# Attention outputs regrouped by transfers instead of TensorE transposes, with two output products and two weight loads in other places

## The chip, the cores and the metric

The kernel runs on one core of one Trainium2 chip. The metric is device time in microseconds for one execution, as the median of the runs of one session. A core has a matmul engine (TensorE), two elementwise engines (VectorE, ScalarE), a general one (GpSimd) and a queue engine (SyncE, in the profile SP) that here issues all transfers.

## The reference

Two blocks run one after the other on 4 sequences of 512 tokens with 256 features. The first is attention with 16 heads of 16 features and an MLP, the second a state space layer and an MLP, and each norm is modulated by a conditioning vector. The change touches the attention of the first block:

```python
q = (xn @ wq + bq).reshape(B, S, H, hd).transpose(0, 2, 1, 3)   # k and v likewise
scores = jnp.einsum('bhqd,bhkd->bhqk', q, k) / math.sqrt(hd)
attn = jax.nn.softmax(scores, axis=-1)
out = jnp.einsum('bhqk,bhkd->bhqd', attn, v)
out = out.transpose(0, 2, 1, 3).reshape(B, S, D)
x = residual + (out @ wo + bo)
...
h = jax.nn.gelu(xn @ w1 + b1, approximate=False)
x = residual + (h @ w2 + b2)
```

## The kernel before

Each engine has its own program, and semaphores tie them together. Attention runs in frames, one per sequence (first, two middle ones, last), and a frame has 16 steps. In a step TensorE computes scores for the row maxima of a head pair (VectorE reduces them, L1104), scores less the maxima for four heads and one key tile, six steps behind (ScalarE takes the exponential, L897), and the product with the values, seven steps behind. The value product of a quad of four heads goes into one bank (PV): each head has 32 of its rows, first 16 rows of values, then 16 equal rows that hold the sum of the exponentials.

Besides that a step may hold turns. `turns_of` lists them, and all of them go through one bank, MISC, one after the other: the turn's TensorE part waits until the turn before it has been read out of the bank (`misc_free`). The first turn of a step stands between its two halves, further ones behind the values. The turns are LT (transposition of the normalised input), Q, K and V (projections), MX (the row maxima transposed), and four that finish the attention of the sequence before:

- OT, once per quad: ScalarE copies PV to OR (L950), TensorE transposes it in four pieces (L1366), VectorE takes the reciprocal of the sums (L1083) and multiplies the values by it into OTK (L1085);
- OB, twice: TensorE transposes OTK back in four pieces (L1370), ScalarE copies it to OF (L872);
- WO, twice: the product of OF with the output weights, added to X by VectorE (L1091).

SP issues everything in program order: the row maxima to the stacks (`negmax`, L443), the stacks of Q and K (`stacks`, L421 and L427), the weights. An issue waits for its semaphore and holds up all that stands behind it.

After the last frame comes the tail frame: the rest of the last attention, with the norm of sequence 0 in front of the first MLP. The MLP runs in frames as well, one per sequence and block. Per tile of 128 hidden features (8 of them) it has an up product, two ScalarE activations (L905, L912), a residue on VectorE (`lo_of`, L1111; fp32 is split in two parts of fewer bits), and two tiles later a down product. W2 of the first block is loaded to WRAW (L485) and split by VectorE (L1108, L1111) ahead of the first residue. The first MLP frame carries the turns left of the last attention (`tail_slot`, `tail_hook`). At its end VectorE splits the next norm, adds the down product to X (`residual`, L1238) and takes the statistics for the state space layer.

Of the kernel before, what the change touches and what calls it, by code (L numbers as in the profile page):

```python
# [25 lines left out]
P = 128  # L26
# [33 lines left out]
def turns_of(kind):  # L60

    first, last, tail = kind == "first", kind == "last", kind == "tail"
    steps = {s: [] for s in range(16)}
    if first:
        steps[0] += [("V", 0, 0)]
        steps[1] += [("V", 0, 1), ("Q", 0, 1)]
        steps[2] += [("K", 0, 1)]
    else:
        steps[0] += [("MX", -1, 3)]
    if not (last or tail):  # L70
        steps[2] += [("LT", 1, 0)]
# [24 lines left out]
    return steps  # L96
# [38 lines left out]
def cond_seq_kernel(nc, x, vecs, cond, wmod, bgate, wqkv, bv, wo, bo, w1_0, w2_0, b2_0,  # L135
                    b_st, b_sw, c_st, w1_1, w2_1, b2_1, out):
    ctx = ExitStack()
    with ctx:
# [39 lines left out]
        RC = sb("RC", [P, 16])  # L178
# [14 lines left out]
        OTK = AO[:, 4096:5120].rearrange("p (t n) -> p t n", t=TT)  # L193
# [91 lines left out]
        rc_ready = sem("rc_ready")  # L285
# [115 lines left out]
        def _(sp):  # L401
# [43 lines left out]

            def frame(b, kind):
# [35 lines left out]


            sp.wait_ge(ffn["w1_lo"], W_CHUNKS)
            sp.dma_start(WRAW[:, :], w2_0).then_inc(s_w2raw, 16)  # L485
            sp.wait_ge(pv_done, 16 * B)
            sp.dma_start(B2_0, b2_0.partition_broadcast(P)).then_inc(s_s5raw, 16)
            sp.dma_start(B2_1, b2_1.partition_broadcast(P)).then_inc(s_s5raw, 16)
            for dst, src in ((B_ST, b_st), (B_SW, b_sw), (C_ST, c_st)):
                sp.dma_start(dst, src).then_inc(s_s5raw, 16)  # L490
# [28 lines left out]
        def _(pool):  # L519
# [37 lines left out]
            g.memset(VA[:, :, :, :, HD:2 * HD].rearrange("p o t h d -> p (o t h) d"), 1.0).then_inc(const_ready, 1)  # L557
# [9 lines left out]
            def va_fill(o):  # L567

                for tt in range(TT):
                    op = g.tensor_copy(VA[:, o, tt, :, 0:HD],  # L570
                                       VS[:, tt, o * P:(o + 1) * P].rearrange("p (h d) -> p h d", h=8))
                op.then_inc(va_ready, 1)
# [245 lines left out]
            def ffn_frame(f, layer, with_s5, with_next, next_s5):  # L818
                if with_s5:
                    ln_rstd_pool(pool, norm_s5(f))  # L820
                    gated_weights(f - 1)
                else:

                    alone(pool, ln_xhat, f + (LN_FFN + 1 + B * layer))
                if isinstance(f, int) and f == 0:
                    pool.wait_ge(s_s5raw, 16 * 5)
                if not with_s5:
                    output_bias(f, layer)
                if with_next:
                    ln_rstd_pool(pool, norm_next(f, with_s5))  # L830
                if with_s5:
                    alone(pool, s5["xn_ready"], 2 * f)
                    output_bias(f, layer)
                if isinstance(f, int) and f == 0:
                    pool.wait_ge(misc_free, ALL_TURNS)
                    state_inputs()
# [5 lines left out]
        def _(act):  # L842
# [5 lines left out]
            def turn(t, what, b, i):  # L848
# [21 lines left out]
                if what == "OB":  # L870
                    act.wait_ge(misc_full, t + 1)
                    a.activation(OF[:, i, :], at_bank, ACT.Copy).then_inc(misc_free, 1)  # L872
# [50 lines left out]
            def frame(b, kind):  # L923
                turns = numbered(b, kind)
                for s in range(16 if kind != "tail" else LAG + 1):
# [19 lines left out]
                    if (kind != "first" or done >= 0) and (kind != "tail" or done < 0) and done % 4 == 3:  # L945
                        q = (done // 4) % 4
                        act.wait_ge(pv_done, 16 * b + (done + 1))
                        if kind == "first":
                            act.wait_ge(gate_ready, len(GATES))
                        a.activation(OR[:, q % 2, :], PV, ACT.Copy).then_inc(pv_evac, 1)  # L950
# [9 lines left out]

            TAIL = numbered(B, "tail")

            def tail_hook(ft):

                for one in TAIL[LAG + 1 + ft] if ft < 5 else []:
                    turn(*one)
# [18 lines left out]
            def ffn_frame(f, layer, with_s5, with_next, next_s5):  # L985
# [3 lines left out]
                for ft in range(FT):  # L989
                    if not (isinstance(f, int) and f == 0 and ft == 0):  # L990
                        hidden(f, layer, ft)
                    if isinstance(f, int) and f == 0:
                        tail_hook(ft)
# [29 lines left out]
                if isinstance(f, int) and f == 0:  # L1023

                    act.wait_ge(s5["bb_t"], 1)
                    a.activation(BBT, MISC[:, 0:D], ACT.Copy).then_inc(s5["bbt"], 1)
                    act.wait_ge(s5["bbt"], 1)
                    a.activation(WB[:, 0, :, :], BBT.rearrange("p (k n) -> p k n", k=KT), ACT.Copy)\
                        .then_inc(s5["wb_hi"], 1)
# [5 lines left out]
        def _(dve):  # L1035
# [21 lines left out]
            def turn(t, what, b, i):  # L1057
# [22 lines left out]
                if what == "OT":  # L1080

                    o = at_bank.rearrange("p (t j c) -> p t j c", t=TT, j=4)
                    v.reciprocal(RC[:, :].rearrange("p (t j) -> p t j", t=TT), o[:, :, :, HD]).then_inc(rc_ready, 1)  # L1083
                    dve.wait_ge(rc_ready, QUADS * b + (i + 1))
                    v.tensor_tensor(OTK[:, :, 64 * i:64 * i + 64].rearrange("p t (j d) -> p t j d", j=4),  # L1085
                                    o[:, :, :, 0:HD],
                                    RC[:, :].rearrange("p (t j) -> p t j", t=TT).unsqueeze(3)
                                    .to_broadcast([P, TT, 4, HD]), ALU.mult).then_inc(misc_free, 1)
# [11 lines left out]
            def row_max(b, s, half):  # L1100
# [4 lines left out]
                             PS1[:, 2 * half:2 * half + 2, :], AX_X).then_inc(s1_free, 1)  # L1105

# [78 lines left out]
            def tail_hook(ft):  # L1185

                for one in TAIL[LAG + 1 + ft] if ft < 5 else []:
                    turn(*one)
                if ft == 5:
                    dve.wait_ge(misc_free, ALL_TURNS)  # L1190
# [49 lines left out]
            def ffn_frame(f, layer, with_s5, with_next, next_s5):  # L1240
# [40 lines left out]
                if isinstance(f, int) and f == 0:  # L1281
                    dve.wait_ge(s5["wb_hi"], 1)
# [8 lines left out]
        def _(pe):  # L1291
# [47 lines left out]
            def turn(t, what, b, i):  # L1339
# [23 lines left out]
                if what == "OT":  # L1363
                    pe.wait_ge(pv_evac, QUADS * b + (i + 1))
                    for qt in range(TT):
                        op = nc.tensor.transpose(at_bank[:, qt * P:(qt + 1) * P], OR[:, i % 2, qt * P:(qt + 1) * P],  # L1366
                                                 IDENT[:, :])
                if what == "OB":
                    for qt in range(TT):
                        op = nc.tensor.transpose(at_bank[:, qt * P:(qt + 1) * P], OTK[:, qt, i * P:(i + 1) * P],  # L1370
                                                 IDENT[:, :])
                if what == "WO":
                    pe.wait_ge(s_rows, 80)
                    for one in range(2):
# [193 lines left out]
            def tail_slot(ft):  # L1568
# [7 lines left out]
                for one in TAIL[LAG + 1 + ft] if ft < 5 else []:  # L1576
                    turn(*one)
                if ft == 5:
                    transpose_norm(norm_next(0, False), ffn["t_full"])
                if ft >= 6:  # L1580
                    up(0, 0, ft)
                    down(0, 0, ft - 2)

            def ffn_frame(f, layer, with_s5, with_next, next_s5):
# [21 lines left out]
                if isinstance(f, int) and f == 0:  # L1606
                    pe.wait_ge(s5_inputs, 1)
                    for k in range(KT):
                        op = nc.tensor.transpose(MISC[:, k * P:(k + 1) * P], BB[:, k * P:(k + 1) * P], IDENT[:, :])
                    op.then_inc(s5["bb_t"], 1)  # L1610
# [62 lines left out]
```

## Time and profile before

| | |
|---|---|
| median of 3 runs | 515.76 us (515.6 to 517.98) |
| the profiled execution, its own time | 517.49 us |
| its span, first to last instruction | 515.7 us |
| TensorE matmul busy | 472.1 us, 92% of the span |
| VectorE / ScalarE / GpSimd busy | 75% / 57% / 30% |
| mean granted TensorE clock | 0.989 of 2.4 GHz |

The profiled execution is one of the slower ones of this kernel, 1.7 us over the median. The chain of work that ended last lies for 67% on TensorE and for 15% on VectorE. Busy shares are averages over the attention (about 60 to 290 us) and the rest, where TensorE is denser. Times in timelines count from the start of the span.

### The profile page before, as it was taken

How to read it: one execution, taken by the hardware profiler on the slowest of the kernel's cores; microseconds unless marked ns; L12 is line 12 of the kernel's file. 1: busy time of each engine (PE TensorE's matmuls, PEld its weight loads, DVE VectorE, ACT ScalarE, POOL GpSimd, SP SyncE). 2: the span in 40 equal slices, each digit the busy share in tenths (PEclk: the TensorE clock that was granted, in tenths of full speed). 3: DMA queues.
4: the chain of work that ended last, by engine and by line, in shares of the span. 5: the costliest groups of instructions: out<-in, count | busy, mean ns of one | idle time of the engine just before them, and what ended most of it. 6: DMA issues, size and time to landing. Idle time of an engine off the chain costs nothing.

```text
span 515.7 us, 8767 instructions
## 1 busy us (share of the span) xinstructions
PE 472.1 (92%) x2866; PEld 312.5 (61%) x2866; DVE 385.4 (75%) x615; ACT 293.0 (57%) x513; POOL 156.3 (30%) x337
## 2 busy tenths in 40 slices
PE   4688799899998999999998999999999898999996
PEld 3355343334642346432433598898989787898985
DVE  3378687988689786888777675899998998746433
ACT  2332467678376683777767844647555753444451
POOL 4126377401003010275782032504032153122100
PEclk9999899999999999999999999999999998999999
DMA  8955224512343123444200350010101000101011
GB/s 301 263 132 108 57 43 90 156 31 60 81 84 83 31 53 81 83 84 83 43 1 3 112 185 3 13 29 0 41 1 42 0 22 21 42 1 41 0 41 42
DMA packets 18384, 33.35 MB, mean 65 GB/s; under 512 B 2096, under 2 KB 7856, under 8 KB 17584
## 3 DMA queue, kind: packets, MB, share of 16 engines
q1 hardware_dynamic: 18352, 32.94, 25.5%
q8 instruction: 18, 0.29, 0.2%
q14 instruction: 14, 0.11, 0.1%
HBM read 11.70 MB, written 2.10 MB: 27 GB/s over the span
## 4 chain that ended last, share of the span: by engine, by line
PE 67%; DVE 15%; ACT 5%; issue 4%; DMA 4%; SPq 2%; POOL 2%; DVEq 0%; ACTq 0%; POOLq 0%
PE bank L1293 45%; PE banks L1293 16%; DVE MX L1104 2%; ACT PT L897 2%; DVE STAT L350 2%; DVE XH L368 2%; PE banks L375 2%; DVE STK L1111 1%; PE bank L1366 1%; DMA PT<-PT 1%; DMA PT<-in_wmod 1%; SPq L427 1%; POOL RSTD L362 1%; ACT AO L950 1%; PE bank L1370 1%
## 5 line engine op out<-in xcount | busy, mean ns | idle before, releaser
L1293 PE MATMUL bank<-STK 128*128 128x256 f32 (+1 forms) x1012 | 199.0, 329 | 11.3 <-ACT PT L897 5.6
L1293 PEld LDWEIGHTS bank<-STK 128*128 128x128 f32 (+1 forms) x1012 | 139.1, 191 | 84.7 <-ACT PT L897 56.3
L1104 DVE TENSOR_REDUCE MX<-banks 128x2 f32<-128x1024 f32 x128 | 154.9, 1221 | 19.3 <-PE banks L1293 18.5
L897 ACT ACTIVATE PT<-bank 128x512 f32<-128x512 f32 x244 | 132.6, 597 | 56.2 <-PE bank L1293 55.0
L1293 PE MATMUL banks<-STK 64*128 64x512 f32 x268 | 99.7, 465 | 0.9 <-DMA STK<-STK 0.6
L1293 PE MATMUL banks<-XN,STK 128*128 128x512 f32 x384 | 100.2, 399 | 0.3
L905 ACT ACTIVATE PT<-banks,VEC_SB 128x512 f32<-128x512 f32 x64 | 44.1, 690 | 80.8 <-PE banks L1293 75.8
L1111 DVE TENSOR_TENSOR STK<-PT,STK 128x512 fp32r<-128x512 f32 (+1 forms) x68 | 50.9, 754 | 40.0 <-ACT STK L912 39.8
L1293 PEld LDWEIGHTS banks<-XN,STK 128*128 128x128 f32 x384 | 68.2, 189 | 17.3 <-ACT STK L912 3.2
L1293 PE MATMUL bank<-PT,AO 128*32 128x512 f32 x512 | 69.0, 612 | 0.0
L360 POOL TENSOR_SCALAR VE<-MV 128x4 f32<-128x4 f32 x16 | 7.8, 488 | 154.2 <-DVE MV L354 154.2
L1293 PEld LDWEIGHTS banks<-STK 64*128 64x128 f32 x268 | 40.7, 185 | 5.3 <-DVE MX L1104 2.1
L912 ACT ACTIVATE STK<-banks,VEC_SB 128x512 fp32r<-128x512 f32 x64 | 43.6, 681 | 0.0
L1293 PE MATMUL bank<-XN,WQ 128*128 128x512 f32 x120 | 36.2, 443 | 7.3 <-DVE XN L383 5.3
L368 DVE TENSOR_SCALAR XH<-X,MV,RSTD 128x256 f32<-128x256 f32 (+1 forms) x64 | 32.4, 568 | 4.8 <-POOL RSTD L362 4.8
L1293 PEld LDWEIGHTS bank<-XN,WQ 128*128 128x128 f32 x120 | 23.6, 208 | 17.6 <-issue 10.1
L563 POOL CAST STK<-STK 128x512 fp32r<-128x512 f32 x7 | 4.3, 612 | 86.6 <-DVE STK L1068 86.6
L1068 DVE SCALAR_TENSOR_TENSOR STK<-bank,VEC_SB,STK 128x512 fp32r<-128x512 f32 x16 | 12.0, 751 | 20.9 <-ACT STK L864 20.8
L815 POOL TENSOR_TENSOR X<-X,AO 128x1024 f32<-128x1024 f32 (+1 forms) x8 | 20.9, 2608 | 20.9 <-DMA AO<-in_c_st 19.2
L864 ACT ACTIVATE STK<-bank,VEC_SB 128x512 fp32r<-128x512 f32 x16 | 11.0, 687 | 28.1 <-PE bank L1293 28.1
L350 DVE BATCH_NORM_STATS2 STAT<-X 128x6 f32<-128x256 f32 (+1 forms) x64 | 22.4, 411 | 3.5 <-DMA X<-in_x 2.6
L383 DVE TENSOR_TENSOR XN<-XNF,XN 128x512 fp32r<-128x512 f32 x32 | 22.2, 694 | 1.1
(128 smaller groups left out, 483.8 us busy)
## 6 DMA issues: line engine op xcount, KB each, us to landing
STK<-STK SPq DMA_DIRECT2D x64, 256.0 KB, 4.2
PT<-in_wmod SPq DMA_DIRECT2D x1, 2560.0 KB, 12.0
X<-in_x SPq DMA_DIRECT2D x4, 512.0 KB, 13.1
WRAW<-in_w SPq DMA_DIRECT2D x2, 1024.0 KB, 6.5
PT<-in_w SPq DMA_DIRECT2D x2, 1024.0 KB, 8.8
PT<-PT SPq DMA_DIRECT2D x16, 128.0 KB, 2.3
out_y<-X SPq DMA_DIRECT2D x8, 256.0 KB, 2.2
WRAW<-in_wqkv SPq DMA_DIRECT2D x1, 768.0 KB, 6.4
```

The lines of the kernel that those rows point to most:

```text
L350: op = nc.vector.bn_stats(STAT[:, tt, :], x_tile(b, tt))
L368: op = nc.vector.tensor_scalar(XH[:, tt, :], x_tile(b, tt), MV[:, tt, 0:1], RSTD[:, tt:tt + 1], ALU.subtract, ALU.mult)
L383: nc.vector.tensor_tensor(parts_(1, k), full[:, k, :], parts_(0, k).bitcast(F32), ALU.subtract).then_inc(ready, 1)
L815: g.tensor_tensor(x_batch(b), x_batch(b), bias.unsqueeze(1).to_broadcast([P, TT, D]), ALU.add).then_inc(x_bias, 1)
L864: a.activation(src[:, i, 0, :], at_bank, ACT.Identity, bias=vec(bias, i)).then_inc(src_hi, 1)
L897: a.activation(PTV[:, kt, j, :], exp_bank(b, s, j), ACT.Exp, scale=SCALE).then_inc(exp_done, 1)
L905: a.activation(HF[:, ft % 2, :], bank[UP_BANK + ft % 2], func, bias=vec(b1, ft))
L912: a.activation(HH[:, ft, :], bank[UP_BANK + ft % 2], func, bias=vec(b1, ft)).then_inc(ffn["h_hi"], 1)
L1068: v.scalar_tensor_tensor(src[:, i, 1 + second, :], at_bank, vec(bias, i), src[:, i, 0, :].bitcast(F32), ALU.add, ALU.subtract).then_inc(mi ...
L1104: v.reduce_max(MX[:, (s // 4) % 2, :, (s // 2) % 2, 2 * (s % 2) + half], PS1[:, 2 * half:2 * half + 2, :], AX_X).then_inc(s1_free, 1)
L1111: return v.tensor_tensor(to, raw, hi.bitcast(F32), ALU.subtract)
L1293: return nc.tensor.matmul(out_, lhsT, rhs, start=start, stop=stop, skip_group_check=True)
```

## The change

The value columns of a head and its columns of ones now alternate in VA, so in PV even rows hold values and odd rows sums. Per quad SP moves one sum row per head into RCI (64 partitions x 32) and the 64 value rows into NUM, both by transfer (`regroup`). VectorE takes the reciprocal in 64x32 (`recip`), SP stores it to device memory (`store_recip`) and reads it back, each head's row spread over 16 partitions, into RB (`spread_recip`). VectorE multiplies NUM by RB for two quads at once into OF (`normalise`). OT and OB are gone. The output products stand in steps 12 and 15 instead of 10 and 11, and for the last sequence at the end of the first MLP frame instead of in its middle. The transposition of the state layer's input weights stands in that frame's tile 6 instead of at its end. On SP, the load of W2 of the first block stands in the tail frame's step 5, the constants in its step 7, and the large weights of the second block behind the last spread. On GpSimd the next norm's reciprocal root goes ahead of the bias in the first MLP frame.

```diff
@@ turns_of
-    if not first:
-        steps[3] += [("OT", -1, 2)]
-    if not first:
-        steps[7] += [("OT", -1, 3)]
-        steps[8] += [("OB", -1, 0)]
-        steps[9] += [("OB", -1, 1)]
-        steps[10] += [("WO", -1, 0)]
-        steps[11] += [("WO", -1, 1)]
-        steps[11] += [("OT", 0, 0)]
-        steps[15] += [("OT", 0, 1)]
+    if not first:
+        steps[12] += [("WO", -1, 0)]
+        steps[12 if tail else 15] += [("WO", -1, 1)]
@@ block.sync
+            def regroup(b, q):
+                alone(sp, pv_evac, b * QUADS + (q + 1))
+                at = slice(64 * (q % 2), 64 * (q % 2) + 64)
+                sp.dma_start(RCI[:, q, :], OR[1:P:32, q % 2, :]).then_inc(sums_moved[q], 16)
+                sp.dma_start(NUM[at, q // 2, :], OR[0:P:2, q % 2, :]).then_inc(values_moved[q], 16)
+            def store_recip(b, q):
+                alone(sp, recip_ready, b * QUADS + (q + 1))
+                sp.dma_start(recip_rows[q, :, :], RC[:, q, :]).then_inc(recip_stored[q], 16)
+            def spread_recip(b, q):
+                at = slice(64 * (q % 2), 64 * (q % 2) + 64)
+                alone(sp, recip_stored[q], b * 16 + 16)
+                sp.dma_start(RB[at, q // 2, :], recip_rows[q, :, :].unsqueeze(1).to_broadcast([4, HD, S]))\
+                    .then_inc(recip_spread[q], 16)
...
+                    for at, what in ((11, regroup), (12, store_recip), (13, spread_recip)):
+                        ago = s - at
+                        if ago % 4 == 0 and -16 < ago <= 4:
+                            q, bb = (ago // 4) % 4, b - (1 if ago < 0 else 0)
+                            if (kind != "first" or ago >= 0) and (kind != "tail" or ago < 0):
+                                what(bb, q)
+                    if kind == "tail" and s == 7:
+                        constant_loads()
+                    if kind == "tail" and s == 5:
+                        sp.wait_ge(ffn["w1_lo"], W_CHUNKS)
+                        sp.dma_start(WRAW[:, :], w2_0).then_inc(s_w2raw, 16)
@@ block.vector
+            def recip(b, q):
+                dve.wait_ge(sums_moved[q], 16 * b + 16)
+                v.reciprocal(RC[:, q, :], RCI[:, q, :]).then_inc(recip_ready, 1)
+            def normalise(b, o):
+                for q in (2 * o, 2 * o + 1):
+                    dve.wait_ge(values_moved[q], 16 * b + 16)
+                    dve.wait_ge(recip_spread[q], 16 * b + 16)
+                v.tensor_tensor(OF[:, o, :], NUM[:, o, :], RB[:, o, :], ALU.mult).then_inc(of_ready, 1)
...
+                    if kind != "tail" and s == 12:
+                        recip(b, 0)
+                    if kind != "first" and s in (0, 4, 8):
+                        recip(b - 1, 1 + s // 4)
+                    if kind != "first" and s in (3, 11):
+                        normalise(b - 1, s // 8)
...
+                if ft == 2:
+                    recip(B - 1, 3)
+                if ft == 6:
+                    normalise(B - 1, 1)
...
                 if isinstance(f, int) and f == 0:
+                    for one in TAIL[12][0:]:
+                        turn(*one)
@@ block.tensor
                 down(f, layer, FT - 2)
+                if isinstance(f, int) and f == 0:
+                    pe.wait_ge(s5["bbt"], 1)
+                    turn(*TAIL[12][0])
                 down(f, layer, FT - 1)
+                if isinstance(f, int) and f == 0:
+                    turn(*TAIL[12][1])
```

On SP's queue, in the tail frame, the load of W2 (WRAW) stood right behind the last row-maximum transfers before:

```order
L443 DMA STK<-NEGMX 2x8x128 [waits misc_free]
L443 DMA STK<-NEGMX 2x8x128
L485 DMA WRAW<-in_w_0 128x2048 [waits w1_lo_ffn]
L487 DMA AO<-in_b_0 128x256 [waits pv_done]
L488 DMA AO<-in_b_1 128x256
```

Now the store (L456) and the spread (L462) of quad 2 stand ahead of it, and the regrouping of quad 3 behind it (RCI, then NUM, which is a part of AO):

```order
L456 DMA recip_rows<-RC 64x32 [waits recip_ready]
L462 DMA RB<-recip_rows 64x1x512 [waits recip_stored2]
L489 DMA WRAW<-in_w_0 128x2048 [waits w1_lo_ffn]
L450 DMA RCI<-AO 64x1x32 [waits pv_evac]
L451 DMA AO<-AO 64x512
```

So the load's place is now behind a wait for VectorE's third reciprocal and one for the transfer of its result.

On VectorE, in the same place, the changed program has the reciprocal of quad 2 (L1125) behind the split of the first norm (L381, L383) and ahead of the split of W2 (L1135, L1138, WRAW):

```order
L381 CAST XN<-XNF 128x512
L383 TENSOR_TENSOR XN<-XNF,XN 128x512
L1125 RECIPROCAL RC<-RCI 64x32
L1135 CAST STK<-WRAW 128x1024
L1138 TENSOR_TENSOR STK<-WRAW,STK 128x1024
```

The reciprocal that the store waits for is thus the last thing ahead of the W2 split.

On TensorE, at the end of the first MLP frame, the last three down products (STK) stood back to back before, and the two transpositions of the state layer's weights (L1609) behind them:

```order
L1293 MATMUL bank<-STK 128x256 [waits h_lo_ffn]
L1293 MATMUL bank<-STK 128x256 x11
L1293 MATMUL bank<-STK 128x256 [waits h_lo_ffn]
L1293 MATMUL bank<-STK 128x256 x11
L1609 MATMUL bank<-IDENT,AO 128x128 [waits s5_inputs]
L1609 MATMUL bank<-IDENT,AO 128x128
```

Now the two output products (WO) stand around the last of them:

```order
L1329 MATMUL bank<-WO,AO 128x256 [waits rows_loaded,of_ready,misc_free,bbt_s5]
L1329 MATMUL bank<-WO,AO 128x256 x3
L1329 MATMUL bank<-STK 128x256 [waits h_lo_ffn]
L1329 MATMUL bank<-STK 128x256 x11
L1329 MATMUL bank<-WO,AO 128x256 [waits of_ready,rows_loaded,misc_free]
L1329 MATMUL bank<-WO,AO 128x256 x3
```

The adds that free the bank stand on VectorE behind the residual adds (L1271) and the statistics (L350, L354):

```order
L1271 TENSOR_TENSOR X<-X,bank 128x512 [waits down_full_ffn,x_bias]
L1271 TENSOR_TENSOR X<-X,bank 128x512 [waits down_full_ffn]
L350 BN_STATS STAT<-X 128x6 [waits down_free_ffn]
L350 BN_STATS STAT<-X 128x6 x3
L354 BN_AGGR MV<-STAT 128x2 [waits ln_stats]
L354 BN_AGGR MV<-STAT 128x2 x3
L1106 TENSOR_TENSOR X<-X,bank 128x512 [waits x_bias,misc_full] x2
```

Before, these two adds stood between residues of the middle tiles of the frame.

## Rows read from the trace of the kernel before

**Rows 1.** Timeline of TensorE, last frame: start us, us, instruction, [idle before <-releaser]

```profile
226.36 0.49 PE L1293 MATMUL bank<-STK 64*128 64x512 f32 x1
227.54 0.49 PE L1293 MATMUL bank<-STK 64*128 64x512 f32 x1 [0.45 <-ACT PT L897]
...
229.45 0.49 PE L1293 MATMUL bank<-STK 64*128 64x512 f32 x1
...
232.64 0.50 PE L1293 MATMUL bank<-STK 64*128 64x512 f32 x1
```

**Rows 2.** The same, second middle frame: starts of steps 9 to 12, 14 and 15

```profile
190.27 0.49 PE L1293 MATMUL bank<-STK 64*128 64x512 f32 x1
...
194.99 0.50 PE L1293 MATMUL bank<-STK 64*128 64x512 f32 x1
...
201.04 0.50 PE L1293 MATMUL bank<-STK 64*128 64x512 f32 x1
...
206.06 0.49 PE L1293 MATMUL bank<-STK 64*128 64x512 f32 x1
...
213.06 0.49 PE L1293 MATMUL bank<-STK 64*128 64x512 f32 x1
...
216.98 0.49 PE L1293 MATMUL bank<-STK 64*128 64x512 f32 x1
```

**Rows 3.** The same, last frame: starts of steps 10 and 11

```profile
251.57 0.49 PE L1293 MATMUL bank<-STK 64*128 64x512 f32 x1
...
255.88 0.50 PE L1293 MATMUL bank<-STK 64*128 64x512 f32 x1
```

**Rows 4.** The same, second middle frame, step 4: the row maxima's transposition

```profile
173.96 0.27 PE L1361 MATMUL bank<-IDENT,MX 128*16 128x128 f32 x1 [1.14 <-DVE AO L1085]
```

**Rows 5.** Timeline of VectorE, tail frame: the W2 split and the first residue

```profile
288.05 0.70 DVE L1108 CAST STK<-WRAW 128x1024 fp32r<-128x1024 f32 x1 [0.16 <-DMA WRAW<-in_w]
...
290.65 1.22 DVE L1111 TENSOR_TENSOR STK<-WRAW,STK 128x1024 fp32r<-128x1024 f32 x1
292.81 0.69 DVE L1111 TENSOR_TENSOR STK<-PT,STK 128x512 fp32r<-128x512 f32 x1 [0.94 <-ACT STK L912]
```

**Rows 6.** Timeline of SP's issues, tail frame: the load of W2

```profile
283.08 0.35 SPq L485 DMA_DIRECT2D WRAW<-in_w  x1
```

**Rows 7.** The line of that load (L485): time from its issue to landing

```profile
DMA to landing us min/median/max: 4.9/4.9/4.9
```

**Rows 8.** The page's DMA issues: KB each, median us to landing

```profile
PT<-PT SPq DMA_DIRECT2D x16, 128.0 KB, 2.3
```

**Rows 9.** Timeline of TensorE, first MLP frame and the start of the next

```profile
295.06 1.67 PE L1293 MATMUL bank<-STK 128*128 128x256 f32 x12
296.57 0.60 PE L1370 MATMUL bank<-IDENT,AO 128*128 128x128 f32 x4
296.92 1.63 PE L1293 MATMUL banks<-XN,STK 128*128 128x512 f32 x6
...
318.87 4.74 PE L1293 MATMUL banks<-XN,STK 128*128 128x512 f32 x18
...
325.78 1.09 PE L375 MATMUL banks<-IDENT,XH 128*128 128x128 f32 x8 [0.73 <-DVE XH L368]
```

**Rows 10.** Timeline of VectorE, first MLP frame: output add, residual adds, behind the statistics

```profile
303.57 0.69 DVE L1091 TENSOR_TENSOR X<-X,bank 128x512 f32<-128x512 f32 x1 [1.05 <-PE bank L1293]
...
318.65 1.28 DVE L1238 TENSOR_TENSOR X<-X,bank 128x512 f32<-128x512 f32 x2
...
321.70 0.39 DVE L1111 TENSOR_TENSOR WQ<-AO,WQ 128x256 fp32r<-128x256 f32 x1
```

**Rows 11.** Slices of 2 us: engines' busy us, PEclk the granted clock

```profile
162.00:164.00 2.00, 1.17 (x8) 0.48 (x4) 1.51 (x5) 1.08 (x2) 2.00 (x5) 1.00 0.95 198
...
166.00:168.00 2.00, 2.00 (x10) 0.20 (x8) 1.97 (x4) 0.99 (x3) 0.47 (x1) 0.50 0.09 30
168.00:170.00 2.00, 2.00 (x14) 1.09 (x10) 1.34 (x2) 1.68 (x3) 0.00 (x0) 0.67 0.00 0
```

More of the change, by code:

```diff
@@ L135, in cond_seq_kernel @@
 def cond_seq_kernel(nc, x, vecs, cond, wmod, bgate, wqkv, bv, wo, bo, w1_0, w2_0, b2_0,
-                    b_st, b_sw, c_st, w1_1, w2_1, b2_1, out):
+                    b_st, b_sw, c_st, w1_1, w2_1, b2_1, out, recip_rows):
     ctx = ExitStack()
@@ L177, in cond_seq_kernel @@
         NEGMX = sb("NEGMX", [16, QUADS, 2, P], F32R)
-        RC = sb("RC", [P, 16])
+        RCI = sb("RCI", [64, QUADS, 32])
+        RC = sb("RC", [64, QUADS, 32])
+        RB = sb("RB", [P, KT, S])
         ONE_ROW = sb("ONE_ROW", [P, 1])
@@ L284, in cond_seq_kernel @@
         va_ready = sem("va_ready")
-        rc_ready = sem("rc_ready")
+        sums_moved = [sem(f"sums_moved{q}") for q in range(QUADS)]
+        values_moved = [sem(f"values_moved{q}") for q in range(QUADS)]
+        recip_ready = sem("recip_ready")
+        recip_stored = [sem(f"recip_stored{q}") for q in range(QUADS)]
+        recip_spread = [sem(f"recip_spread{q}") for q in range(QUADS)]
+        of_ready = sem("of_ready")
         x_bias = sem("x_bias")
@@ L444, in negmax, with constant_loads @@
                                  NEGMX[:, q, part, :].bitcast(F32)).then_inc(negmax_ready[q], 16)
+            def regroup(b, q):
[11 more added lines that the diff above has]
+                    .then_inc(recip_spread[q], 16)
+            def constant_loads():
+                sp.wait_ge(pv_done, 16 * B)
+                sp.dma_start(B2_0, b2_0.partition_broadcast(P)).then_inc(s_s5raw, 16)
+                sp.dma_start(B2_1, b2_1.partition_broadcast(P)).then_inc(s_s5raw, 16)
+                for dst, src in ((B_ST, b_st), (B_SW, b_sw), (C_ST, c_st)):
+                    sp.dma_start(dst, src).then_inc(s_s5raw, 16)
             def frame(b, kind):
@@ L480, in _ @@
             frame(B, "tail")
[L484 to L490, printed above, removed]
             sp.dma_start(RAW1, w1_1).then_inc(s_raw1, 16)
@@ L824, in ffn_frame @@
                     alone(pool, ln_xhat, f + (LN_FFN + 1 + B * layer))
-                if isinstance(f, int) and f == 0:
-                    pool.wait_ge(s_s5raw, 16 * 5)
-                if not with_s5:
+                first = isinstance(f, int) and f == 0
+                if not with_s5 and not first:
                     output_bias(f, layer)
@@ L830, in ffn_frame @@
                     ln_rstd_pool(pool, norm_next(f, with_s5))
+                if first:
+                    pool.wait_ge(s_s5raw, 16 * 5)
+                    output_bias(f, layer)
                 if with_s5:
@@ L834, in ffn_frame @@
                 if isinstance(f, int) and f == 0:
-                    pool.wait_ge(misc_free, ALL_TURNS)
+                    for q in (2, 3):
+                        pool.wait_ge(sums_moved[q], 16 * B)
+                        pool.wait_ge(values_moved[q], 16 * B)
                     state_inputs()
@@ L949, in frame @@
                             act.wait_ge(gate_ready, len(GATES))
+                        if kind != "first":
+                            act.wait_ge(sums_moved[(q + 2) % 4], 16 * b)
+                            act.wait_ge(values_moved[(q + 2) % 4], 16 * b)
                         a.activation(OR[:, q % 2, :], PV, ACT.Copy).then_inc(pv_evac, 1)
@@ L958, in _ @@
             frame(B, "tail")
[L961 to L966, printed above, removed]
             def w1_hi(c):
@@ L991, in ffn_frame @@
                         hidden(f, layer, ft)
-                    if isinstance(f, int) and f == 0:
-                        tail_hook(ft)
+                    if isinstance(f, int) and f == 0 and ft == 6:
+                        act.wait_ge(s5["bb_t"], 1)
+                        a.activation(BBT, MISC[:, 0:D], ACT.Copy).then_inc(s5["bbt"], 1)
+                        act.wait_ge(s5["bbt"], 1)
+                        a.activation(WB[:, 0, :, :], BBT.rearrange("p (k n) -> p k n", k=KT), ACT.Copy)\
+                            .then_inc(s5["wb_hi"], 1)
                     if with_s5 and ft == 2:
@@ L1022, in ffn_frame @@
                         w2_hi(1)
[L1023 to L1029, printed above, removed]
             ffn_frames(act, ffn_frame)
@@ L1079, in turn @@
                         .then_inc(misc_free, 1)
[L1080 to L1088, printed above, removed]
                 if what == "WO":
@@ L1185, in tail_hook @@
             def tail_hook(ft):
[L1187 to L1190, printed above, removed]
+                if ft == 2:
+                    recip(B - 1, 3)
+                if ft == 6:
+                    normalise(B - 1, 1)
             def s5_step(f, ft):
@@ L1362, in turn @@
                                              IDENT[:, :])
[L1363 to L1371, printed above, removed]
                 if what == "WO":
                     pe.wait_ge(s_rows, 80)
+                    pe.wait_ge(of_ready, KT * b + KT)
                     for one in range(2):
@@ L1575, in tail_slot @@
                     up(0, 0, ft + 1)
-                for one in TAIL[LAG + 1 + ft] if ft < 5 else []:
-                    turn(*one)
                 if ft == 5:
@@ L1582, in tail_slot @@
                     down(0, 0, ft - 2)
+                if ft == 6:
+                    pe.wait_ge(s5_inputs, 1)
+                    for k in range(KT):
+                        op = nc.tensor.transpose(MISC[:, k * P:(k + 1) * P], BB[:, k * P:(k + 1) * P], IDENT[:, :])
+                    op.then_inc(s5["bb_t"], 1)
             def ffn_frame(f, layer, with_s5, with_next, next_s5):
@@ L1669 @@
     out = nc.dram_tensor("out_y", (B, S, D), F32, kind="ExternalOutput").ap()
-    cond_seq_kernel(nc, *args, out)
+    recip_rows = nc.dram_tensor("recip_rows", (QUADS, 4, S), F32, kind="Internal").ap()
+    cond_seq_kernel(nc, *args, out, recip_rows)
     r = run_bass_kernel_spmd(nc, [arrays], core_ids=[0])
```

15 lines of the change are left out of this document (4 added, 11 removed).

## The prediction, made before the changed kernel had run

> **What bounds the kernel now.** I read the granted clock first, then the chain of work that ended last (most of it lies on TensorE), then each engine's timeline through one attention frame, and last the stretch from 275 to 326 us where attention hands over to the MLP. In a plain attention step TensorE is not the bound: such a step lasts 3.09 us, and TensorE sits idle 0.45 us in it for an exponential of ScalarE [rows 1]. A step with one group of four transposes (OT) lasts 3.19, only 0.1 more [rows 1]: the wait hides the rest of it. Where a step also carries a projection or an output product, TensorE is the bound and every matmul counts. The second middle frame shows it: step 9 takes 4.72 us, step 10 takes 6.05, step 11 takes 5.02, and step 14 with a lone K projection 3.92 [rows 2]. A step whose only extra is one output product takes 4.31 [rows 3]. From 293 to 325 us TensorE runs almost without a gap, so a stall there is paid in full.
>
> **The change, attention frames.** Of a middle frame, step 9 loses the OB transposes and keeps one V projection, step 10 loses the output product, step 11 loses the output product and OT. Steps 9 and 10 then look like step 14 (3.92), step 11 like a plain one (3.09): (4.72 - 3.92) + (6.05 - 3.92) + (5.02 - 3.09) = 4.9 us gained. The two output products come back in steps 12 and 15, each at 4.31 - 3.09 = 1.22 us: 2.4 lost. Behind the one in step 12 comes Q in the same bank; VectorE must first add 128x512 (0.69 us [rows 10]), of which about 0.3 shows. Steps 7, 8 and 15 lose transposes that hide all but 0.1 each: 0.3 gained. In step 4 TensorE's transposition of the row maxima waits 1.14 us for VectorE's multiply behind OT [rows 4]. That goes, but VectorE is nearly full there, with normalise and two reciprocals put in, so I take 0.5 of it. Sum: 4.9 - 2.4 - 0.3 + 0.3 + 0.5 = 3.0 per middle frame, 6.0 for two. In the last frame the output products only move; what goes is one group of transposes behind an output product (0.6 [rows 9]) and 0.1 here and there: 0.8. The first frame has two OT steps and no output product: 0.3. **Attention: -7.1 us.** The lower bound of the gain is 4.5 (no gain in step 4, and the waits at step 13 twice as long), the upper one 9 (step 4 in full, and other steps shorter by an ACT copy that is gone).
>
> VectorE's own work stays level: four reciprocals and four 128x256 multiplies go, four reciprocals of 64x32 and two 128x512 multiplies come. For the reciprocal no row has the shape; it lies between nothing and the 0.69 us of a 128x512 add [rows 10]. I take 0.3, as it has a sixteenth of the columns. SP's queue gets 16 more issues per frame, but the waits it adds have room: from a reciprocal to the normalise that needs its spread are three steps, over 9 us, against two transfers of 2.3 us [rows 8] and their issues. Behind a waiting store or spread on SP stand only the stacks of the next frame, needed five or more steps later. The row-maximum transfers are issued ahead of the store in their step. That cover costs nothing; what it costs if it is gone is a rival below.
>
> **The first new stall.** In the tail frame the load of the first layer's W2 now stands on SP behind the store and the spread of quad 2, and the store waits for VectorE's reciprocal of quad 2, which stands behind the split of the normalised activations. Before, the load was issued at 283.08 [rows 6], landed 4.9 us later [rows 7], and VectorE, free 0.16 us earlier, started on it at 288.05 [rows 5]. So VectorE was free at 287.9. Now: reciprocal done 288.2; store issued and landed 2.3 + 0.1 later, 290.6; spread issued (0.35 to 0.5), load issued 291.1. That is 8.0 later than 283.08, so it lands at 296.1. VectorE's in-order queue has both halves of the W2 split behind it (288.05 to the end of the last piece at 290.65 + 1.22: 3.8 us) and behind those the residue of the first hidden tile (0.69) [rows 5]: 300.6. TensorE's first down product needs it; before it ran at 295.06 [rows 9]. TensorE stalls: **+5.6 us**. ScalarE's third hidden tile waits for the same residue, but it is needed later than the down product. Two groups of OB transposes behind it are gone, 0.35 us each (296.57 to 296.92 [rows 9]): **-0.7**. The output products of the last batch move to the end of the frame, at the same price.
>
> **The second new stall.** There the two output products share one bank. TensorE's second may start only when VectorE has added the first, and VectorE does that after both residual adds and the statistics, and the residual waits for TensorE's last down product, which ends where frame 1 begins (318.87 before [rows 9]). Before, the first residual add to the end of the statistics took from 318.65 to 321.70 [rows 10], 3.05 us, its first add a little ahead of TensorE's end. With the add of 0.69 behind it and 0.2 to 0.6 saved at its head, TensorE stands idle **+3.3 us** between the last down product and the second output product. This exceeds the 1.5 us that the output product itself takes, which is only moved. What it covers: the wait of 0.73 us before the transposes at 325.78 [rows 9] vanishes, because that chain started at the same residual: **-0.7**.
>
> **The clock.** After a gap the granted clock falls from 2.4 to 1.2 GHz for a while: in two slices of 2 us it was 0.50 and 0.67, which is 1.0 + 0.66 = 1.7 us of work lost; shortly before, TensorE had been busy 1.17 of 2 us only [rows 11]. A gap of 5.6 us will do it too: **+1.7**. The gap of 3.3 us may do it again; half a chance, **+0.8**.
>
> **Sum:** -7.1 + 5.6 - 0.7 + 3.3 - 0.7 + 1.7 + 0.8 = +2.9 us. The profiled execution took 517.49 us with a span of 515.7; so the changed one would be near 520.4 with a span of 518.6. The median of the runs is 515.76, 1.7 lower than the profiled one, and I add the same sum to it: **518.7 us**. A measurement of this kernel can tell about 0.5%, 2.6 us, from no change.
>
> **A row against a rule.** The spread carries 128 KB and the load behind it 1,024 KB. If the spread ran on all engines it would cost the load 128/1024 of its transfer time, under 0.4 us. From 128 KB in 2.3 us [rows 8] and 1,024 KB in 4.9 [rows 7] a load takes 2.6 us for 896 KB, or 56 KB on each of 16 engines. If the spread's bytes fell on four engines, 32 KB each, those would be 1.5 us behind, less the 0.4 of a head start: +1.1 us on the first stall, 519.8 us in all. The Trainium skill, "DMA: Bandwidth & Descriptors", section "Why a DMA increments its semaphore by 16 and not by 1", says that the engines used are at most as many as divide the slowest dimension of both sides; the spread's source has four rows there. The sum above goes without it; no row of before shows such a transfer.
>
> **The rivals.**
> (a) The forecast: 518.7, its own range 516.4 to 521.3 (one dip or two, attention gain 5.5 to 8). Chance 0.48.
> (b) The spread on four engines makes the first stall longer: 519.8. Chance 0.12.
> (c) Other side: the W2 load hides. If VectorE got to the reciprocal of quad 2 before the split (it does not in the order) or the store landed in well under a microsecond, the load would be used when it lands at 291 or before, the first stall and its dip would vanish: -7.1 - 0.7 + 3.3 - 0.7 + 0.8 = -4.4, 511.4 us. It decides at a load issue of about 285.5, as before the split of W2 had 2.5 us to spare (from 291.9 to the end of the residue at 293.5 and to 295.06, less the residue). For it: the load was hidden before; against it: only 0.16 us lay between VectorE's readiness and the load. Chance 0.10.
> (d) No change that can be measured: attention gains its upper bound and only one dip comes: -9 + 5.6 - 0.7 + 3.3 - 0.7 + 1.7 = +0.2, 516.0. Chance 0.20.
> (e) The transfers are late inside the frames too: normalise holds up VectorE and with it the row maxima, or the output product. If attention gained nothing, the sum is +10.0, 525.8. It decides when a spread lands over 9 us after its reciprocal; against it stands 2.3 us a transfer. Chance 0.10.
>
> The range reaches from 512.5 (most of c stays out) to 523.5 (most of e stays out). Slower by over 0.5% (above 518.3): of (a) 0.33, (b) 0.09, (e) 0.10: 0.52. Within 0.5%: (a) 0.15, (b) 0.03, (d) 0.17: 0.35. Faster: (c) 0.10 and 0.03 of (d): 0.13.
>
> **What would show it.** In the profile after: steps 9 and 10 of a middle frame near 3.9 us and 11 near 3.1; steps 12 and 15 near 4.4; the W2 load issued at about 8 us behind the end of the tail's normalisation transposes; TensorE idle 5 to 6 us ahead of the first down product with VectorE's W2 split as releaser, and idle 3 us ahead of the second late output product; a slice with half clock behind the first. Wrong if the load is issued before the split of the activations ends, if the second output product starts right behind the last down product, or if an attention step waits for a spread.

## The result and the profile after

| | before | changed |
|---|---|---|
| median of 4 runs each, one session | 516.02 us (515.6 to 517.98) | 522.6 us (521.12 to 522.98) |
| ratio, 95% interval | | 1.0091 [1.0059, 1.0122] |
| profiled execution, its span | 517.49 us, 515.7 us | 521.12 us, 519.3 us |

The changed kernel is slower by 0.9%, 4.7 us by the ratio; the two medians of the table lie 6.6 us apart. The prediction had 518.7 us and a chance of 0.52 for slower. Between the profiled executions the sum was +2.9 us and the spans show +3.6. The medians lie further apart than that, since the profiled execution of before was one of its slower ones and that of the changed kernel its fastest.

The head of the page after:

```profile
span 519.3 us, 8650 instructions
...
PE 460.6 (89%) x2770; PEld 303.5 (58%) x2770; DVE 382.2 (74%) x607; ACT 288.7 (56%) x505; POOL 156.9 (30%) x337
```

TensorE is busy for 11.5 us less (472.1 before) and the span is 3.6 us longer: what went was work, what came was waiting.

**Where the time went, by marks.** The transposition of the row maxima occurs at the same places of both programs, so its starts cut the timelines of TensorE at the same work. Before, first the one in step 8 of the first frame, then those in step 0 of the two middle frames, of the last frame and of the tail frame:

```profile
65.17 0.27 PE L1361 MATMUL bank<-IDENT,MX 128*16 128x128 f32 x1
93.65 0.28 PE L1361 MATMUL bank<-IDENT,MX 128*16 128x128 f32 x1 [0.15 <-DVE MX L1104]
156.70 0.28 PE L1361 MATMUL bank<-IDENT,MX 128*16 128x128 f32 x1
221.06 0.27 PE L1361 MATMUL bank<-IDENT,MX 128*16 128x128 f32 x1 [0.16 <-DVE MX L1104]
273.92 0.27 PE L1361 MATMUL bank<-IDENT,MX 128*16 128x128 f32 x1 [0.24 <-DVE MX L1104]
```

The same transpositions after:

```profile
66.31 0.28 PE L1397 MATMUL bank<-IDENT,MX 128*16 128x128 f32 x1
94.58 0.28 PE L1397 MATMUL bank<-IDENT,MX 128*16 128x128 f32 x1
155.60 0.28 PE L1397 MATMUL bank<-IDENT,MX 128*16 128x128 f32 x1
216.57 0.28 PE L1397 MATMUL bank<-IDENT,MX 128*16 128x128 f32 x1
269.30 0.27 PE L1397 MATMUL bank<-IDENT,MX 128*16 128x128 f32 x1
```

The further marks are the first down product (295.06 before) and the transpositions ahead of the second MLP frame's norm (325.78 before) [rows 9]. TensorE after, from the tail frame on:

```profile
296.69 2.90 PE L1329 MATMUL bank<-STK 128*128 128x256 f32 x12 [6.11 <-DVE STK L1138]
...
318.15 1.78 PE L1329 MATMUL bank<-STK 128*128 128x256 f32 x12
323.13 1.99 PE L1329 MATMUL bank<-WO,AO 128*128 128x256 f32 x8 [3.20 <-DVE X L1106]
...
330.86 1.03 PE L375 MATMUL banks<-IDENT,XH 128*128 128x128 f32 x8
```

| piece | before | after | difference | forecast |
|---|---|---|---|---|
| start to the first mark | 65.17 | 66.31 | +1.1 | 0 |
| first frame from there | 28.48 | 28.27 | -0.2 | -0.3 |
| first middle frame | 63.05 | 61.02 | -2.0 | -3.0 |
| second middle frame | 64.36 | 60.97 | -3.4 | -3.0 |
| last frame | 52.86 | 52.73 | -0.1 | -0.8 |
| to the first down product | 21.14 | 27.39 | +6.2 | +5.6 |
| first MLP frame | 30.72 | 34.17 | +3.5 | +4.4 |
| rest | 189.9 | 188.4 | -1.5 | 0 |

The differences add up to +3.6, the forecasts to +2.9. Three of them are the clock or the start and not the change: the first one came out between -1.4 and +2.5 in kernels that don't differ there; in the second middle frame the dip of before [rows 11] is missing; and a dip of before at 432 to 436 us is missing in the rest. Of the two middle frames, only the first compares undisturbed. The first piece holds dips of the granted clock that come and go: before, 0.67 and 0.50 in the slices from 56 to 60; after, 0.50 to 0.89 from 30 to 36 and 0.50 to 0.71 from 58 to 66; none in experiment 4, whose first mark is the earliest (63.79).

### The profile page after: what moved, and what is told of

The parts are those of the page before. It is cut to its first block, busy times and chain, and to the rows that moved or that the text cites. A ratio compares the mean times of both kernels' runs of the same rounds, so it can differ in the third digit from the quotient of the medians.

```text
span 519.3 us, 8650 instructions
## 1 busy us (share of the span) xinstructions
PE 460.6 (89%) x2770; PEld 303.5 (58%) x2770; DVE 382.2 (74%) x607; ACT 288.7 (56%) x505; POOL 156.9 (30%) x337
## 4 chain that ended last, share of the span: by engine, by line
PE 65%; DVE 15%; ACT 6%; DMA 5%; issue 4%; SPq 3%; POOL 2%; DVEq 0%; ACTq 0%; POOLq 0%
PE bank L1329 47%; PE banks L1329 16%; ACT PT L927 4%; DVE STK L1138 2%; DVE MX L1119 2%; DVE XH L368 2%; PE banks L375 2%; DVE STAT L350 1%; DMA WRAW<-in_w 1%; DMA PT<-in_wmod 1%; DMA PT<-PT 1%; DMA STK<-STK 1%; DVE XN L383 1%; DVE XN L381 1%; SPq L427 1%
## 5 line engine op out<-in xcount | busy, mean ns | idle before, releaser
L1329 PE MATMUL banks<-STK 64*128 64x512 f32 x268 | 102.4, 470 | 1.8 <-DMA STK<-STK 1.5
L1138 DVE TENSOR_TENSOR STK<-PT,STK 128x512 fp32r<-128x512 f32 (+1 forms) x68 | 49.2, 729 | 45.1 <-ACT STK L942 44.8
L1329 PE MATMUL bank<-XN,WQ 128*128 128x512 f32 x120 | 34.7, 428 | 6.9 <-DVE XN L383 5.3
L350 DVE BATCH_NORM_STATS2 STAT<-X 128x6 f32<-128x256 f32 (+1 forms) x64 | 22.2, 407 | 3.0 <-DMA X<-in_x 2.7
L383 DVE TENSOR_TENSOR XN<-XNF,XN 128x512 fp32r<-128x512 f32 x32 | 22.2, 694 | 1.1
```

The lines of the kernel that those rows point to most:

```text
L350: op = nc.vector.bn_stats(STAT[:, tt, :], x_tile(b, tt))
L383: nc.vector.tensor_tensor(parts_(1, k), full[:, k, :], parts_(0, k).bitcast(F32), ALU.subtract).then_inc(ready, 1)
L1138: return v.tensor_tensor(to, raw, hi.bitcast(F32), ALU.subtract)
L1329: return nc.tensor.matmul(out_, lhsT, rhs, start=start, stop=stop, skip_group_check=True)
```

## The first stall

SP's issues after, tail frame:

```profile
283.94 0.51 SPq L456 DMA_DIRECT2D recip_rows<-RC  x1
285.66 0.55 SPq L462 DMA_DIRECT2D RB<-recip_rows  x1
286.25 0.45 SPq L489 DMA_DIRECT2D WRAW<-in_w  x1
```

VectorE after, same stretch:

```profile
283.57 0.34 DVE L1125 RECIPROCAL RC<-RCI 64x32 f32<-64x32 f32 x1
292.13 0.69 DVE L1135 CAST STK<-WRAW 128x1024 fp32r<-128x1024 f32 x1 [8.22 <-DMA WRAW<-in_w]
...
295.86 1.29 DVE L1138 TENSOR_TENSOR STK<-PT,STK 128x512 fp32r<-128x512 f32 x2
```

The chain is the predicted one: reciprocal of quad 2, store, spread, load, split, residue, down product. VectorE waits 8.22 us for the load and TensorE 6.11 us for VectorE. In this trace the store took 1.7 us to land (issue to the spread's issue, 283.94 to 285.66), less than the 2.3 that I took. The load took more: the line of the load says

```profile
DMA to landing us min/median/max: 5.9/5.9/5.9
```

where it was 4.9 before [rows 7]. The DMA share shows why. In a slice of half a microsecond in which only the spread of quad 1 was moving, it was 0.25 (last column but one):

```profile
276.00:276.50 0.50, 0.00 (x0) 0.00 (x0) 0.50 (x3) 0.40 (x1) 0.00 (x0) 1.00 0.25 98
```

A share of 0.25 is what four of the 16 engines, busy throughout, would show; the trace doesn't list the engines one by one. Four engines that carry the spread's 128 KB would be late with their part of the load, and its end looks so: from 291.00 to 291.50 the share was back at 0.25, where it had been 0.81 to 1.04 from 288.00 to 290.50. Over all kernels of this study, the load took 4.7 to 5.1 us where no spread stood right ahead of it (six traces) and 5.4 to 5.9 where one did (three traces). So this is rival (b): 1.0 us here, and 0.3 to 1.2 between the ranges; the prediction had worked out 1.1. The trace agrees with the rule of the Trainium skill, "DMA: Bandwidth & Descriptors", section "Why a DMA increments its semaphore by 16 and not by 1", that the engines in use are limited by the slowest dimension of source and destination: four rows, four engines, share 0.25.

Slices of 2 us show the clock behind the stall (TensorE's busy us right behind the slice's length, its granted clock the third from the end):

```profile
296.00:298.00 2.00, 1.31 (x6) 1.34 (x7) 2.00 (x5) 1.27 (x2) 0.00 (x0) 0.50 0.00 0
...
300.00:302.00 2.00, 2.00 (x12) 1.67 (x11) 0.00 (x0) 0.41 (x1) 2.00 (x2) 0.83 0.04 8
...
320.00:322.00 2.00, 0.00 (x0) 0.00 (x0) 1.97 (x6) 0.00 (x0) 0.00 (x0) 1.00 0.00 0
```

The clock was at 1.2 GHz when TensorE came back, and the down and up products to the next transpositions took 11.8 us (296.69 to 308.46), where with the clock at 2.4 GHz they took 9.9 (290.39 to 300.29) in the first experiment below: 1.9 us, against the forecast of 1.7. The second stall, in the last row, left the clock alone this time.

## The second stall

VectorE after, end of the first MLP frame:

```profile
319.32 1.33 DVE L1271 TENSOR_TENSOR X<-X,bank 128x512 f32<-128x512 f32 x2 [1.26 <-PE bank L1329]
...
322.42 0.65 DVE L1106 TENSOR_TENSOR X<-X,bank 128x512 f32<-128x512 f32 x1
```

The add that frees the bank comes behind residual and statistics, as read from the order; TensorE waits 3.20 us (forecast 3.3), and the wait before the transpositions is gone.

## The experiments

All ratios are against the kernel before on the same chip. It ran there again, with a median of 517.58 us (18 runs) beside experiments 1 to 4 and 517.99 us (15 runs, another chip) beside the later ones, so the ratios don't follow from the 516.02 us above. "Changed kernel" below has the ratio 1.0091.

**1. The load of W2 two steps earlier** (SP):

```diff
-                    if kind == "tail" and s == 5:
+                    if kind == "tail" and s == 3:
                         sp.wait_ge(ffn["w1_lo"], W_CHUNKS)
```

> The load of W2 stands in the tail frame's step 3 instead of step 5, so ahead of the store and the spread of quad 2; all else as changed. Theory A (the load's place makes the first stall): it is issued near 279 and lands near 284, when VectorE is free; TensorE's gap of 6.1 us ahead of its first down product goes, and the half clock behind it (2.0 us or a little more) with it: 522.6 - 8.3 = 514.3 us, within 513 to 516. Theory B (the loss lies in the transfers and waits of the attention frames): the tail has room elsewhere, and the time stays at 521 to 523.

516.2 us (9 runs), ratio 0.9962 [0.9935, 0.9988], 1.3% or 6.7 us below the changed kernel and not the 8.3 us expected. The load was issued ahead of the store and took 4.9 us; VectorE started the split without a wait, and TensorE's stall was gone, its dip too:

```profile
290.39 1.60 PE L1329 MATMUL bank<-STK 128*128 128x256 f32 x12
...
309.98 1.78 PE L1329 MATMUL bank<-STK 128*128 128x256 f32 x12
314.96 3.78 PE L1329 MATMUL bank<-WO,AO 128*128 128x256 f32 x8 [3.21 <-DVE X L1106]
```

The second stall has the same length as before, but here the clock fell behind it (0.50 in the slices from 316 to 320). From the second output product to the transpositions it took 10.7 us (314.96 to 325.66) against 7.7 in the changed kernel (323.13 to 330.86): the dip costs 3.0 us. It is most of what this trace falls short by: its span of 514.4 us is 4.9 below the changed kernel's.

**2. The first late output product is added ahead of the residual** (VectorE):

```diff
+                if isinstance(f, int) and f == 0:
+                    turn(*TAIL[12][0])
                 residual(f, layer)
...
-                    for one in TAIL[12][0:]:
+                    for one in TAIL[12][1:]:
```

> VectorE adds the first of the two late output products ahead of the residual adds instead of behind the statistics; all else as changed. Theory A (the one bank and VectorE's order make the second stall): TensorE's gap of 3.2 us ahead of the second output product goes, 519.4 us. Rival: the chain residual, statistics, norm is the real bound there, as before the change with its wait of 0.73 us; the gap moves to the transposes of the next frame, and 1.5 to 2.5 us come back: 520.1 to 521.1 us. Theory B: 522 to 523.

518.33 us (10 runs), ratio 1.0024 [0.9996, 1.0053], 0.7% below the changed kernel. The second output product runs right behind the down product, the first stall stays:

```profile
295.28 2.90 PE L1331 MATMUL bank<-STK 128*128 128x256 f32 x12 [5.67 <-DVE STK L1138]
...
318.06 1.89 PE L1331 MATMUL bank<-WO,AO 128*128 128x256 f32 x8
```

**3. Both edits together.**

> Both edits: the load of W2 in step 3, and the first late output product added ahead of the residual. Theory A: the two stalls are independent, 522.6 - 8.3 - 3.2 = 511.1 us, which is below the kernel before (516.0) by what the attention frames gain, some 5 us. Rival: the stalls cover each other and the sum is less than its parts, 513 to 515. Theory B: 521 to 523.

509.98 us (4 runs), ratio 0.9843 [0.9814, 0.9873]; repeated on the chip of experiments 5 to 7:

> The kernel with the earlier W2 load and the add ahead of the residual again, on the same chip as the one with the output product in step 11, so that the two can be compared: ratio 0.984 as before (0.981 to 0.987).

509.99 us (6 runs), ratio 0.9853 [0.981, 0.9896]. With both stalls gone the kernel beats the one before by 1.5%. TensorE waits neither ahead of the first down product nor ahead of the second late output product:

```profile
293.90 1.59 PE L1331 MATMUL bank<-STK 128*128 128x256 f32 x12
...
315.10 1.89 PE L1331 MATMUL bank<-WO,AO 128*128 128x256 f32 x8
```

Alone the edits brought 1.3% and 0.7%, together 2.5%. It would fit that with only one taken away the other stall still brought a dip in each trace; but the intervals leave room for the edits simply adding up, so that isn't shown.

**4. The load two steps later**, behind the constants (`s == 7`):

> The dose the other way: the load of W2 in the tail frame's step 7, behind the regrouping of quad 3 and the five loads of constants. It is then issued near 293.4 instead of 286.25, 7 us later, with no spread in flight beside it. Theory A: each microsecond of the load's delay is one of TensorE's: with a load of 4.9 instead of 5.9 us, 6 us more, 528.6 us, within 528 to 530. Theory B: no change, 522 to 523. Between them, if another chain took over soon: 524 to 526.

529.04 us (4 runs), ratio 1.0219 [1.0192, 1.0246]. SP, then TensorE:

```profile
290.85 0.43 SPq L489 DMA_DIRECT2D WRAW<-in_w  x1
```

```profile
303.09 2.90 PE L1329 MATMUL bank<-STK 128*128 128x256 f32 x12 [15.03 <-DVE STK L1138]
```

Counted from the last mark (266.78 here, 269.30 in the changed kernel) the load was issued 7.1 us later, and it landed 7.6 us after its issue instead of 5.9, behind five constants of 128 KB. The two add up to 8.8 us, and the stall grew by 8.9. It follows the load's place in both directions: none, 6.11 and 15.03 us. The ratio rose by 1.3% or 6.6 us only; what gave the rest back in the runs without a trace isn't shown.

**5. The load between store and spread** (the same line, `s == 4`):

> Changed kernel, but in the tail the W2 load stands between the store and the spread of quad 2 instead of behind both. Theory A (the spread ahead of it lies on four of the DMA engines and makes the load take 5.9 us instead of 4.9): the load, now ahead of the spread, is issued about 1.6 us earlier (near 284.6) and takes 4.9 again; it lands 2.6 us earlier and the first stall falls from 6.1 to near 3.5 us; ratio near 1.004. Theory B (the length of 5.9 has another reason, such as the traffic of the weights in the neighbourhood): the load takes 5.9 again, the stall falls by 1.6 only, to 4.5; ratio near 1.006.

522.94 us (6 runs), ratio 1.0104 [1.0065, 1.0142]: no gain, though the mechanism is theory A's. SP:

```profile
282.95 0.51 SPq L456 DMA_DIRECT2D recip_rows<-RC  x1
283.51 0.57 SPq L489 DMA_DIRECT2D WRAW<-in_w  x1
284.68 0.56 SPq L462 DMA_DIRECT2D RB<-recip_rows  x1
```

Its landing time (line of the load) and TensorE:

```profile
DMA to landing us min/median/max: 5.1/5.1/5.1
```

```profile
293.24 2.90 PE L1329 MATMUL bank<-STK 128*128 128x256 f32 x12 [3.61 <-DVE STK L1138]
...
320.31 3.78 PE L1329 MATMUL bank<-WO,AO 128*128 128x256 f32 x8 [3.21 <-DVE X L1106]
...
330.76 1.03 PE L375 MATMUL banks<-IDENT,XH 128*128 128x128 f32 x8
```

The load ahead of the spread took 5.1 us instead of 5.9 and the stall fell from 6.11 to 3.61 (expected 3.5). The first down product started 3.45 us earlier than in the changed kernel (1.0 of it from the start of the execution), and the transpositions at 330.76 only 0.1 earlier. In this trace the clock took it: it fell behind the shorter stall as well, and also behind the second one, where the changed kernel's trace had none:

```profile
320.00:322.00 2.00, 1.69 (x4) 1.41 (x5) 0.26 (x1) 0.00 (x0) 1.84 (x3) 0.50 0.00 0
```

That second dip cost 2.7 us (320.31 to 330.76 is 10.45, against 7.73). The five executions without a trace had mean granted clocks of 0.965 to 0.969, the traced one 0.978, and the changed kernel's four 0.976 to 0.983. That points the same way, though a mean doesn't say where the dips lie.

**6. The first output product of an attention frame in step 11** instead of behind the values of step 12 (tail frame unchanged):

```diff
+    if not (first or tail):
+        steps[11] += [("WO", -1, 0)]
...
-    if not first:
+    if tail:
         steps[12] += [("WO", -1, 0)]
...
-                    if kind != "first" and s in (3, 11):
+                    if kind != "first" and s in (3, 10):
```

> Changed kernel, but in the middle and last frames the first output product stands in the middle of step 11 instead of behind the value products of step 12 (and the normalise ahead of it one step earlier). The late frames and both stalls stay. Theory A (an output product put where TensorE waits for ScalarE costs 1.22 us, behind the values its full 1.93): about 0.7 us less in each of three frames, and the wait of Q for VectorE's add (0.24) goes in each: 2.5 to 3 us less than the changed kernel, ratio near 1.004, 519.8 us; step 12 falls from 5.03 to near 3.1 us and step 11 rises from 3.19 to near 4.3. Theory B (normalise now comes too early for its spread, or VectorE is full in step 10): the gain is eaten by waits, ratio stays at 1.009 or above.

522.42 us (10 runs), ratio 1.009 [1.0057, 1.0122]: no gain. The trace shows both theories at work. In the changed kernel, first middle frame, steps 11, 12, 13 and 14 begin at

```profile
134.33 0.50 PE L1329 MATMUL bank<-STK 64*128 64x512 f32 x1
...
137.52 0.50 PE L1329 MATMUL bank<-STK 64*128 64x512 f32 x1
...
140.62 1.99 PE L1329 MATMUL bank<-WO,AO 128*128 128x256 f32 x8
142.55 0.49 PE L1329 MATMUL bank<-STK 64*128 64x512 f32 x1
...
146.76 0.49 PE L1329 MATMUL bank<-STK 64*128 64x512 f32 x1
```

so step 12 took 5.03 us: the output product, behind the values, costs its full 1.93. With it in step 11 the steps begin at

```profile
135.06 0.50 PE L1332 MATMUL bank<-STK 64*128 64x512 f32 x1
...
136.09 1.99 PE L1332 MATMUL bank<-WO,AO 128*128 128x256 f32 x8 [0.29 <-DVE AO L1135]
...
139.67 0.49 PE L1332 MATMUL bank<-STK 64*128 64x512 f32 x1
...
142.77 0.50 PE L1332 MATMUL bank<-STK 64*128 64x512 f32 x1
...
146.67 0.49 PE L1332 MATMUL bank<-STK 64*128 64x512 f32 x1
```

11.61 us for the three steps instead of 12.43, a gain of 0.8 in this frame; by the marks the two middle frames take 0.8 and 0.7 less. The last frame takes 0.8 more, by a wait of VectorE's normalise for the spread, and TensorE's for the normalise. VectorE, then TensorE:

```profile
243.48 0.33 DVE L1128 RECIPROCAL RC<-RCI 64x32 f32<-64x32 f32 x1
...
250.83 0.75 DVE L1135 TENSOR_TENSOR AO<-AO,RB 128x512 f32<-128x512 f32 x1 [1.08 <-DMA RB<-recip_rows]
```

```profile
251.73 1.97 PE L1332 MATMUL bank<-WO,AO 128*128 128x256 f32 x8 [1.61 <-DVE AO L1135]
```

The last frame has short steps (3.1 us), so the transfers' 7.3 us from reciprocal to landing no longer fit into two of them. What is left, about 0.7 us, is less than the comparison can tell.

**7. Edits 1, 2 and 6 together.**

> Changed kernel with three edits together: the W2 load one reciprocal pair earlier in the queue, the first of the two late output products added ahead of the residual, and the output product in step 11. If the effects add up: about 2.5 us below the kernel with the first two alone (ratio 0.9843, 510.0 us), so ratio near 0.979, 507.5 us, below both kernels. If the output product in step 11 gives nothing: ratio 0.984.

508.49 us (6 runs), ratio 0.9827 [0.9784, 0.9871]; beside it on the same chip the kernel of 3 had 509.99. It is below both kernels, by 1.7% and 2.6%; that it is below the kernel of 3 can't be told (the intervals overlap).

## Why the prediction came out as it did

**Right:** both stalls, their chains and places, and the direction. The runs show the cause and don't only argue it: taking the two stalls away turns +0.9% into -1.5%, and moving the load moves the first stall to 0 or 15 us. The second stall was 3.20 us for 3.3, and the MLP frame +3.5 for +4.4, of which 0.8 stood for half a chance of a second dip that this trace did not have. Rivals (c), (d) and (e) fell: the load didn't hide, the time rose by more than 0.5%, and VectorE's normalise (L1132, 8 times) never sat idle for a spread in the changed kernel.

**Wrong in size: the attention term, -7.1 us.** The undisturbed middle frame gained 2.0 us and not 3.0. Steps 9, 10 and 11 came out as forecast (3.96, 3.95, 3.19 for 3.92, 3.92, 3.09). The step that failed is "The two output products come back in steps 12 and 15, each at 4.31 - 3.09 = 1.22 us": that price was read from a step whose output product stood between the halves, where it hides 0.7 of its 1.93 us in the wait for ScalarE [rows 3]. Behind the values nothing hides it: 1.93 in step 12, which took 5.03 us where 4.4 had been named as a sign (step 15, with the product between the halves, took 4.25). Also, of the wait in step 4, 1.05 us in this frame before and 1.14 in the second [rows 4], 0.94 stays in both,

```profile
110.32 0.28 PE L1397 MATMUL bank<-IDENT,MX 128*16 128x128 f32 x1 [0.94 <-DVE MX L1119]
```

so 0.1 to 0.2 came back and not 0.5. The two make the missing 1.0. In the last frame the same 0.7 is missing. Two middle frames at -2.0 (the second taken to be like the first, since a dip lies in its before), with -0.2 and -0.1, make -4.3 us for the term; that is outside the lower bound of 4.5 that the prediction gave.

**Wrong in size: the first stall, +5.6 us.** The piece measured +6.2. VectorE's queue was done at 283.9, some 4 us ahead of before's, since attention ended 4.6 earlier; this cancels in the sum. Counted from the last mark it was free 0.3 us later than before. The store was 0.6 faster than taken and the load 1.0 slower, by rival (b), which was priced but left out of the sum.

**Close only because errors cancel:** the sum. Against the forecast of the pieces, attention without the clock was 2.8 us worse (-4.3 for -7.1) and the hand-over 0.6 worse; the MLP frame was 0.9 better, and the dips of the kernel before that are missing after (1.4 us in the second middle frame, 1.5 in the rest) less the start (1.1) another 1.8 better. That leaves the 0.7 between +2.9 and +3.6. The forecast's own range of 516.4 to 521.3 leaves out the median of 522.6; before's median of 516.02 with the ratio on it, 520.7, lies inside.

**Open:** why the clock leaves a stall of 3.2 us alone in one trace and falls in another. Of five traces with that stall, two show a dip behind it (experiments 1 and 5) and three none (the changed kernel, 4 and 6). Whether experiment 5 missed its gain for this reason in all its runs isn't shown either: only one execution of each kernel has a trace.

## What to carry to other kernels

Price a moved matmul by the slot that it goes to: here an output product cost 1.22 us between the halves of a step that waits for ScalarE, and 1.93 behind the values. When a chain of small transfers (reciprocal, store, spread) goes onto an in-order queue, list what stands behind it with a due time; here one load of 1 MB cost more than all transposes that the chain replaced, and an earlier place in the queue turned the loss into a gain. Look at the gaps that remain when you take one out: in two traces a gap of 3.2 us that had cost its length alone was followed by a dip of 2.7 and 3.0 us once the gap ahead of it was shorter or gone.

## What the runs showed of the hardware

- A gap of TensorE of 3.2 us was followed by 1.2 GHz in two of five traces; the dip cost 2.7 and 3.0 us more, nearly as much as the gap itself. The one gap of 3.6 us was followed by it too.
- A store of 8 KB to device memory landed 1.7 us after its issue; a spread with four source rows moved at a DMA share of 0.25, and a load of 1,024 KB right behind it took 5.4 to 5.9 us instead of 4.7 to 5.1.
